# Four stacked residual layers on 8 cores: summing tanh from PSUM on VectorE, and chunks of 24 steps

### Which function is being tuned?

```python
x = x + _L0_cond_ref(x, ...)   # h' = tanh(x_t @ Wx.T + h @ Wh.T), h0 = cond; adds the h before each step
x = x + _L1_cond_ref(x, ...)   # u = a*(u - s) + (1-a)*(x_t @ W.T + s @ Vz); s = (u > 1); adds s
x = x + _L2_cond_ref(x, ...)   # 2 shared experts: (silu(x@w1.T) * (x@w3.T)) @ w2.T / 2
                               # 8 routed: gelu(x@w1.T) @ w2.T * gate, gates of the best 2 of 8
                               # by sigmoid([x, cond] @ W_router.T) + bias; the sum / 4
x = x + _L3_cond_ref(x, ...)   # conv of 32 taps in time (taps = cond), proj = conv @ Wp + bp,
                               # state = decay*state + dt*softplus(proj[:64])*(x @ Ws + bs),
                               # y = tanh(proj[64:])*state, out = y @ Wo + bo
return x
```

### What does the change do?

- ScalarE no longer writes tanh to a buffer h_rnn; it writes the high half and the copy in PSUM. The copy gets room for four steps in each of two banks, and VectorE adds it to x in two additions for every eight steps. GpSimd's addition of h_rnn goes. TensorE waits for these additions before it writes into the same bank.
- Chunks have 24 steps (96 tokens): 11 chunks, the first of 64 tokens, and the last of 96 in place of 64. Their pieces of work are laid over the slots at the same rate of tokens.
- The convolution's groups are (0,3), (3,5), (5,7) and four of one chunk each; the last group has 96 tokens in place of 192.
- GpSimd multiplies with the gates in a slot that lies a fixed number behind the chunk's router (before: two slots behind the product), and there are 8 buffers for the hidden layer in place of 6. VectorE does 4 steps of the gates to a slot for every chunk (before: 2, and 4 for the last two chunks).
- The output goes in 8 blocks (seven over all but the last group, one for the last group), 3 of which ScalarE copies out, before in 9, 4 of them by ScalarE.

```diff
@@ -47,7 +47,7 @@
-CHUNK_STEPS, EDGE_STEPS = P // B, 16
+CHUNK_STEPS, EDGE_STEPS = 24, 16
 CHUNK_ENDS = list(range(EDGE_STEPS, T, CHUNK_STEPS)) + [T]
@@ -55,7 +55,7 @@
 HID_BANKS = 3
-HIDS, SPLITS = 6, 6
+HIDS, SPLITS = 8, 6
@@ -101,11 +101,14 @@
 OUT_LAG, LATE_OUT_LAG = 4, 6
-FIRST_HIGH_AFTER, HIGH_AFTER, LOW_AFTER = 6, 3, 4
+HIGH_AFTER, LOW_AFTER = 3, 4
 LATE_HIGH_AFTER, LATE_LOW_AFTER = 4, 6
+GATES_AFTER, LATE_GATES_AFTER = 11, 9
 LAST_RATE = 3
-
+OUT_BLOCKS = 8
+
+H_TURNS = SPIKE_STEPS // 2
 WARM_STEPS = 10
@@ -161,19 +164,23 @@
-HIGH_AT = [at + (FIRST_HIGH_AFTER if SHARED_UNITS <= n < UNITS else HIGH_AFTER if n < LATE_UNIT else LATE_HIGH_AFTER) for n, at in enumerate(HIDDEN_AT)]
-LOW_AT = [min(at + (FIRST_HIGH_AFTER + 1 if SHARED_UNITS <= n < UNITS else LOW_AFTER if n < LATE_UNIT else LATE_LOW_AFTER), OUTPUT_AT[n] - 1) for n, at in enumerate(HIDDEN_AT)]
+
+GATED_AT = [max(at + 2, CHUNK_AT[n // UNITS] + (GATES_AFTER if n // UNITS < CHUNKS - 1 else LATE_GATES_AFTER)) for n, at in enumerate(HIDDEN_AT)]
+EVEN_AT = [at + 2 if n % UNITS < SHARED_UNITS else GATED_AT[n] for n, at in enumerate(HIDDEN_AT)]
+HIGH_AT = [min(at + (HIGH_AFTER if n < LATE_UNIT else LATE_HIGH_AFTER) - 2, OUTPUT_AT[n] - 2) for n, at in enumerate(EVEN_AT)]
+LOW_AT = [min(at + (LOW_AFTER if n < LATE_UNIT else LATE_LOW_AFTER) - 2, OUTPUT_AT[n] - 1) for n, at in enumerate(EVEN_AT)]
+assert all(a < b for a, b in zip(HIDDEN_AT, HIGH_AT)) and all(a <= b < c for a, b, c in zip(HIGH_AT, LOW_AT, OUTPUT_AT))
 X3_AT = [OUTPUT_AT[UNITS * c + UNITS - 1] for c in range(CHUNKS)]
-GROUPS = [(0, 2), (2, 4), (4, 5), (5, 6), (6, 7), (7, 9)]
+GROUPS = [(0, 3), (3, 5), (5, 7), (7, 8), (8, 9), (9, 10), (10, 11)]
 LAST_GROUP = len(GROUPS) - 1
-SUMMED_TAPS, SUMMED_EVERY = [13, 13, 11, 11, 11, 4], [2, 1, 1, 1, 1, 1]
+SUMMED_TAPS, SUMMED_EVERY = [13, 11, 11, 11, 11, 11, 4], [2, 1, 1, 1, 1, 1, 1]
@@ -186,7 +193,7 @@
-    each = 2 if c < CHUNKS - 2 else 4
+    each = 4
     return range(1 + each * (n - 2), min(GATE_OPS, 1 + each * (n - 1))) if n >= 2 else []
@@ -224,10 +231,10 @@
                 g += 1
-                late = sum(336 if n < UNITS * (CHUNKS - 1) else 187 for _, n, _ in moe_at(g)) or 600
+                late = sum(255 for _, n, _ in moe_at(g)) or 600
                 wide = [n for n in units_at(W1_AT, g - 2) + units_at(HIDDEN_AT, g - 2) if n % UNITS < SHARED_UNITS] + units_at(LOW_AT, g)
                 busy = sum(69 + 2 * CHUNK_TOKENS[n // UNITS] * 25 // 24 for n in wide)
-                busy += 335 * (g in X3_AT) + 170 * any(2 <= g - at - 1 <= GATE_OPS // 2 + 1 for at in CHUNK_AT)
+                busy += 335 * (g in X3_AT) + 640 * any(2 <= g - at - 1 <= GATE_OPS // 4 + 1 for at in CHUNK_AT)
                 room = min(room, cost) + (SLOT_ROOM if g < CHAIN_SLOTS else LATE_ROOM * late) - busy
@@ -329,7 +336,6 @@
         stream_split = [sb(f"stream_split{j}", [P, KD, TOKENS], F16) for j in range(2)]
-        h_rnn = sb("h_rnn", [P, KD, TOKENS])
         h_split = [sb(f"h_split{j}", [P, KD, TOKENS], F16) for j in range(2)]
@@ -377,14 +383,14 @@
         rnn_cols, spike_cols = KD * (WARM_TOK + RNN_TOK // 2), KD * (WARM_TOK + SPIKE_TOK)
-        h_exact = [b[:, rnn_cols:rnn_cols + KD * B].rearrange("p (k n) -> p k n", n=B) for b in rnn_bank]
+        h_exact = [b[:, rnn_cols:rnn_cols + H_TURNS * KD * B].rearrange("p (k s b) -> p k s b", k=KD, b=B) for b in rnn_bank]
         ps_logits, ps_cond = spike_bank[:, spike_cols:spike_cols + N_ROUTED], y_bank[:, 0:N_ROUTED]
         ps_last = view(hid_bank[0], 2 * P)
-        out_banks = [view(b, P) for b in (*rnn_bank, spike_bank, y_bank, *hid_bank[1:], dve_bank)]
+        out_banks = [view(b, 2 * P) for b in (*rnn_bank, spike_bank, y_bank, *hid_bank[1:], dve_bank)]
@@ -399,7 +405,7 @@
         rnn_sums, h_hi_done, h_ready, h_lo_done = sem("rnn_sums"), sem("h_hi_done"), sem("h_ready"), sem("h_lo_done")
-        h_exact_done = sem("h_exact_done")
+        x1_start = sem("x1_start")
         x1_done, x1_hi_done, x1_lo_done = sem("x1_done"), sem("x1_hi_done"), sem("x1_lo_done")
@@ -456,12 +462,16 @@
+        h_exact_of = lambda t: h_exact[(t - 1) % 2][:, :, t % SPIKE_STEPS // 2, :]
         both = lambda row: row[:].rearrange("p (k n) -> p k n", k=1).broadcast_to((P, KD, D))
-        RNN_READY, V_PREP, SPIKE_PREP = 4, 11, 14
+        RNN_READY, V_PREP, SPIKE_PREP = 3, 11, 14
         POST_COPIES = 4
-        COPIED = range(1, CHUNKS, 2)
+        CUTS = [round(j * HEAD.stop / (OUT_BLOCKS - 1)) // B * B for j in range(OUT_BLOCKS)] + [TOKENS]
+        out_block = lambda c: slice(CUTS[c], CUTS[c + 1])
+        out_size = lambda c: CUTS[c + 1] - CUTS[c]
+        COPIED = (1, 3, 5)
         added_before = lambda c: sum(d not in COPIED for d in range(c))
@@ -473,7 +483,9 @@
-        STORED = [(0, 3), (3, 5), (5, 7), (7, CHUNKS)]
+        STORED = [(0, 2), (2, 4), (4, 6), (6, OUT_BLOCKS)]
+
+        added_h = lambda t: 2 * (t // SPIKE_STEPS) + max(0, t % SPIKE_STEPS - (SPIKE_STEPS - 3))
...
@@ -542,6 +554,7 @@
                 wait(pe, h_hi_done, t)
+                wait(pe, x1_done, added_h(t - 1))
                 for mt in range(KD):
...
@@ -684,6 +697,7 @@
                             pe.wait_ge(x_lo_done, r + 1)
+                            pe.wait_ge(x1_done, added_h(g))
                             rnn_inputs(r, q)
...
@@ -764,8 +778,7 @@
                     nc.scalar.activation(h_split[0][:, :, step(g + 1)], at, ACT.Tanh, scale=1.0 / W_SCALE).then_inc(h_hi_done, 1)
-                    nc.scalar.activation(h_rnn[:, :, step(g + 1)], at, ACT.Tanh, scale=1.0 / W_SCALE).then_inc(h_ready, 1)
-                    nc.scalar.activation(h_exact[g % 2], at, ACT.Tanh, scale=1.0 / W_SCALE).then_inc(h_exact_done, 1)
+                    nc.scalar.activation(h_exact_of(g + 1), at, ACT.Tanh, scale=1.0 / W_SCALE).then_inc(h_ready, 1)
                 for j in pieces_at(g):
...
@@ -848,7 +861,6 @@
             nc.vector.tensor_copy(h_split[0][:, :, step(0)], cond).then_inc(cond_hi_done, 1)
-            nc.vector.tensor_copy(h_rnn[:, :, step(0)], cond).then_inc(rnn_ready, 1)
             dve.wait_ge(wh_hi_done, 1)
@@ -976,11 +988,19 @@
+            def add_h(j, odd):
+
+                first = 1 if j == 0 and not odd else 0
+                at = stream[:, :, in_stream(slice(j * SPIKE_TOK, (j + 1) * SPIKE_TOK))].rearrange("p k (s q b) -> p k s q b", q=2, b=B)[:, :, first:, odd, :]
+                if j == 0:
+                    dve.wait_ge(x_loaded, 16)
+                nc.vector.tensor_tensor(at, h_exact[(odd + 1) % 2][:, :, first:, :], at, ALU.add).then_inc(x1_done, 1)
+
             def add_out(c):
                 for kd in range(KD):
-                    at = stream[:, kd, in_stream(chunk(c))]
-                    nc.vector.scalar_tensor_tensor(at, out_banks[c % len(out_banks)][:, kd, 0:CHUNK_TOKENS[c]], out_bias[:, kd:kd + 1], at, ALU.add, ALU.add).then_inc(out_done, 1)
+                    at = stream[:, kd, in_stream(out_block(c))]
+                    nc.vector.scalar_tensor_tensor(at, out_banks[c % len(out_banks)][:, kd, 0:out_size(c)], out_bias[:, kd:kd + 1], at, ALU.add, ALU.add).then_inc(out_done, 1)
@@ -998,14 +1018,18 @@
-                    dve.wait_ge(h_exact_done, g + 1)
-                    nc.vector.tensor_tensor(h_split[1][:, :, step(g + 1)], h_exact[g % 2], h_split[0][:, :, step(g + 1)], ALU.subtract).then_inc(h_lo_done, 1)
+                    dve.wait_ge(h_ready, g + 1)
+                    nc.vector.tensor_tensor(h_split[1][:, :, step(g + 1)], h_exact_of(g + 1), h_split[0][:, :, step(g + 1)], ALU.subtract).then_inc(h_lo_done, 1)
+                    if (g + 1) % SPIKE_STEPS >= SPIKE_STEPS - 2:
+                        add_h((g + 1) // SPIKE_STEPS, (g + 1) % 2)
                 if 0 <= s < T:
                     nc.vector.tensor_tensor(v_split[1][:], v_in, v_split[0][:], ALU.subtract).then_inc(v_lo_done, 1)
+                if g == 0:
+                    nc.vector.tensor_tensor(stream[:, :, in_stream(step(0))], stream[:, :, in_stream(step(0))], cond, ALU.add).then_inc(x1_start, 1)
                 if g in W_SPIKE_AT:
...
@@ -1118,11 +1142,9 @@
                     at = stream[:, :, in_stream(cols)]
-                    pool.wait_ge(h_ready, SPIKE_STEPS * (j + 1) - 1)
                     if j == 0:
-                        pool.wait_ge(rnn_ready, RNN_READY)
-                    nc.gpsimd.tensor_tensor(at, at, h_rnn[:, :, cols], ALU.add).then_inc(x1_done, 1)
-                    pool.wait_ge(x1_done, j + 1)
+                        pool.wait_ge(x1_start, 1)
+                    pool.wait_ge(x1_done, 2 * (j + 1))
                     nc.gpsimd.tensor_copy(stream_split[0][:, :, cols], at).then_inc(x1_hi_done, 1)
@@ -1151,7 +1173,7 @@
                     nc.gpsimd.tensor_tensor(stream_split[1][:, :, cols], stream[:, :, in_stream(cols)], stream_split[0][:, :, cols], ALU.subtract).then_inc(x_lo_done, 1)
-                for n in units_at(HIDDEN_AT, g - 2):
+                for n in units_at(GATED_AT, g):
```

(14 more changed lines are left out.)

### What did one profiled run look like?

One profiled execution on the slowest core, in us unless ns is written; L12 is line 12 of the kernel. 1 busy time (PEld: TensorE's weight loads), 2 busy tenths in 40 slices (PEclk: granted clock), 3 DMA queues, 4 the chain that ended last, 5 costly groups with the idle time before them and its releaser, 6 DMA issues.

```text
span 391.5 us, 22267 instructions; the slowest of 8 cores (386.7 to 391.5 us)
## 1 busy us (share of the span) xinstructions
PE 353.6 (90%) x8918; PEld 336.8 (86%) x8918; DVE 307.4 (78%) x1713; ACT 229.7 (59%) x1247; POOL 229.7 (59%) x441
## 2 busy tenths in 40 slices
PE   1679978999799999999999989899999998979896
PEld 1568877999799999999999888789899997979795
DVE  2578698668356799986578799999788989998874
ACT  4457566546466465547655765566665573776805
POOL 0877658722452258448743687569544875896750
PEclk9999999999899999999999999999999999998899
DMA  7985400000200010011002000020002000110003
GB/s 182 310 282 170 120 4 30 6 4 21 40 5 3 19 44 5 4 22 40 3 5 54 7 5 4 4 56 7 2 6 57 4 4 4 56 30 3 3 2 107
DMA packets 6871, 16.99 MB, mean 43 GB/s; under 512 B 1776, under 2 KB 3056, under 8 KB 6768
## 3 DMA queue, kind: packets, MB, share of 16 engines
q1 hardware_dynamic: 6768, 15.57, 14.0%
HBM read 14.49 MB, written 1.08 MB: 40 GB/s over the span
## 4 chain that ended last, share of the span: by engine, by line
PE 64%; DVE 20%; issue 6%; POOL 3%; ACT 3%; DMA 2%; SPq 1%; DVEq 0%; POOLq 0%; ACTq 0%
PE rnn_bank L523 19%; PE hid_bank L523 18%; PE spike_bank L523 12%; PE y_bank L523 12%; DVE hid_lo L1047 4%; DVE dve_bank L967 3%; PE hid_bank L635 2%; DVE dve_bank L993 2%; DMA small<-small_w 2%; DVE w_split L1018 2%; DVE minus_kept L1005 1%; DVE h_split L1002 1%; DVE spikes L996 1%; DVE conv L967 1%; DVE act_g L1027 1%
## 5 line engine op out<-in xcount | busy, mean ns | idle before, releaser
L523 PE MATMUL rnn_bank<-h_split,wh_split 128*128 128x40 f16 (+3 forms) x3060 | 133.9, 182 | 20.8 <-DVE h_split L1002 11.4
L523 PEld LDWEIGHTS rnn_bank<-h_split,wh_split 128*128 128x128 f16 x3060 | 110.9, 98 | 31.8 <-DVE h_split L1002 15.2
L523 PE MATMUL hid_bank<-stream_split,w_split 128*128 128x128 f16 (+1 forms) x1728 | 119.8, 214 | 2.6 <-DVE act_g L1027 2.5
L766 ACT ACTIVATE h_split<-rnn_bank 128x8 f16<-128x8 f32 x255 | 45.4, 178 | 123.1 <-PE rnn_bank L523 121.6
L523 PEld LDWEIGHTS hid_bank<-stream_split,w_split 128*128 128x128 f16 x1728 | 92.9, 98 | 2.8 <-DVE act_g L1027 2.6
L523 PE MATMUL spike_bank<-spikes,v_split 128*128 128x40 f16 (+3 forms) x2040 | 91.8, 180 | 1.5 <-DVE spikes L996 1.4
L523 PE MATMUL y_bank<-hid_hi,w_split 128*128 128x128 f16 (+1 forms) x864 | 91.3, 215 | 1.5 <-DVE hid_lo L1047 0.8
L993 DVE TENSOR_TENSOR dve_bank<-spike_bank,minus_kept 128x8 f32<-128x8 f32 x256 | 43.6, 170 | 53.1 <-PE spike_bank L523 50.8
L1162 POOL TENSOR_TENSOR hid<-hid,gates_all 128x256 f32<-128x256 f32 (+1 forms) x72 | 59.4, 827 | 39.5 <-DMA gates_all<-gates_scratch 20.0
L1173 POOL TENSOR_TENSOR tap_sum<-tap_sum,tap_product 128x128 f32<-128x128 f32 (+2 forms) x114 | 65.3, 584 | 26.0 <-ACT tap_product L817 25.8
L523 PE MATMUL y_bank<-hid_lo,w_split 128*128 128x128 f16 (+1 forms) x432 | 75.2, 215 | 0.0
(11 more groups left out here) (145 smaller groups left out, 483.2 us busy)
## 6 DMA issues: line engine op xcount, KB each, us to landing
rows<-big_w SPq DMA_DIRECT2D x14, 512.0 KB, 7.1
gates_all<-gates_scratch SPq DMA_DIRECT2D x7, 512.0 KB, 4.8
stream<-x_t SPq DMA_DIRECT2D x1, 896.0 KB, 12.8
small<-small_w SPq DMA_DIRECT2D x1, 772.0 KB, 7.4
small<-small_w SPq DMA_DIRECT2D x1, 571.0 KB, 9.9
gates_all<-gates_scratch SPq DMA_DIRECT2D x2, 256.0 KB, 3.7
out_t<-stream SPq DMA_DIRECT2D x2, 256.0 KB, 2.5
out_t<-stream SPq DMA_DIRECT2D x1, 320.0 KB, 2.8
```

Source lines behind the costliest of these rows:

```text
L523: last = nc.tensor.matmul(out, w, v, start=first and j == 0, stop=j == len(pairs) - 1, skip_group_check=True)
L766: nc.scalar.activation(h_split[0][:, :, step(g + 1)], at, ACT.Tanh, scale=1.0 / W_SCALE).then_inc(h_hi_done, 1)
```

### How fast was the old version?

| | us |
|---|---|
| median of 3 runs | 391.77 |
| lowest, highest | 391.51, 394.12 |
| the profiled execution | 393.34 |
| its span on the slowest core | 391.5 |
| TensorE busy | 353.6 (90%) |
| VectorE busy | 307.4 (78%) |
| ScalarE busy | 229.7 (59%) |
| GpSimd busy | 229.7 (59%) |

### Faster or slower?

New time over old: 1.0691, so slower.

The changed kernel takes 419.22 us (median of 4 runs, 417.89 to 420.39), the kernel before 392.63 us in the same comparison: a ratio of 1.0691, 95% interval 1.0642 to 1.074. It is slower by 26.6 us; the forecast was 386 us. The profiled execution took 418.83 us (before: 393.34 us), and its slowest core has a span of 416.8 us (before: 391.5 us).

What follows compares the result with a forecast made beforehand. From about 200 us on TensorE and VectorE share the bound. 391.8 - 5 (tanh) - 2 (TensorE's idle time) - 3 (end) + 4 (VectorE's extra work) = 385.8 us; predicted 386 us, 379 to 394.

Steps and rivals of the forecast that it cites:

- the end: After the chain of steps: shorter folded taps on TensorE, beside 26 late VectorE taps (6 us) and the scan; 3 us gained.
- The folded taps: At the end on TensorE: 9.10 us at 192 columns, estimated 5.6 us at 96.
- The tanh sum: In the steps: one ScalarE tanh per step removed, each step's loop 0.17 us shorter where nothing else fills it; 5 us gained.
- Moving expert work into the steps: About 5 us of experts' work moves into the steps; TensorE's idle time takes 2 us, VectorE's extra work shows 4 us.
- The price of a product itself: Experts' products on TensorE: twelve take about 0.51 us for 96 tokens, so 11 chunks cost what 9 did.
- VectorE's load: VectorE's 24 us more delay spikes and low halves in late steps: 14 us unhidden, 396 us; slower by over 1% at 0.18.

### Why was the prediction wrong?

**The main cause.** The output waits for a long scan over the head, that is all tokens but those of the last group. The change makes the last group one chunk, so the head now ends with the last chunk but one, and that chunk's taps on VectorE were not done when the expert work ended: the group ahead of it is complete only at 371.6 us, 1.1 us after the last expert sum has ended, and this one's 42 taps (21 for each half of the features) take 9.6 us more. The scan starts at 393.4 us in place of 375.1. With this grouping alone put into the kernel before (old chunks, no tanh sum) the time rose from 391.5 to 412.0 us, by 20.5 us, where the whole change costs 26.6. The changed kernel with its last two chunks put back into one group took 411.4 us, and with the scan moved behind the late taps as well (the taps of the last group that VectorE can do only after the last expert sum) 400.4 us: 18.8 of 26.6 us come back by two edits at the end. Moving the scan alone gave 3.5 us. The order counts for more than it did before: a last chunk of 24 steps has 26 late taps where one of 16 steps had 10, and 22 of them stand behind a scan that has to wait, where 6 stood behind one that did not.

**The step that failed: the end.** The prediction took the end as folded taps on TensorE, shorter with 96 columns, beside 26 late taps on VectorE and the scan, and gave 3 us back. It priced the taps that VectorE still has to do for the last group (26 of 0.23 us, which held: 22 of them took 5.0 us behind the scan) and not those of the group before, nor what the scan needs ahead of it: the group's merge, its projection, ScalarE's softplus and GpSimd's two products. From the last expert sum to the last addition it measured 43.2 us (370.2 to 413.4) against 19.2 us before (369.1 to 388.3): 24 us more in place of 3 us less. The order was in the diff: the head's last projection now stands behind the last expert sum in the program, and stood ahead of it before.

**The clock, not in the sum at all.** In the changed kernel TensorE's granted clock was at its lower level (0.50, 1.2 GHz) while TensorE was busy 0.36 of 8 us, from 374 to 382 us. Under the folded taps it came back to 1.00 (2.4 GHz), and it fell again while TensorE waited 5.7 us for the late taps. The output then ran at 0.50 and took 11.8 us up to the last addition, before 7.5 us at 1.00: 4.3 us of the loss. Two kernels with the same output shapes tell the price of such a wait. With both edits at the end TensorE waited 0.9 us ahead of the output, the clock was 1.00 and the output took 6.6 us; with half of the taps of two late chunks left out as well, TensorE waited 3.1 us, the clock was 0.53 and the output took 11.4 us. The Trainium skill says in "TensorE: Matmul & The Clock Gate", section "Part 1: The HAM clock gate (the "warmup" mystery)", that a gate passes part of the clock's pulses by how busy the engine was recently; the falls with the waits of 5.7 and 3.1 us agree with it.

**The folded taps** (the taps of the last group that TensorE does through the projection's weights) were put at 5.6 us for 96 columns. They took 8.17 us, for the most part at the lower clock (0.57 from 385 to 393 us). The output did not wait for them: TensorE stood 5.7 us behind them until the late taps were done.

**The tanh sum: right in direction, too large.** 5 us were forecast for one tanh per step less on ScalarE, with VectorE adding tanh to x from PSUM. Put alone into the kernel before, it brought the time from 391.49 to 389.65 us, a ratio of 0.9943 (0.9919 to 0.9968), so 1.8 us. In the traces the last expert sum came at 364.3 in place of 369.1 us on the slowest core, 4.8 us sooner, and 3.5 us sooner by the median of the eight cores; of the kernel before, the traced execution took 393.34 us, more than the median. The gain was to come for the most part out of TensorE's wait for the low halves, 7.6 us before. With the tanh sum alone this wait was still 7.4 us, so that way is not borne out, and where the 1.8 us came from stays open. VectorE's additions of 0.18 us each, 64 of them, did not delay the steps.

**Moving expert work into the steps: too cheap.** With chunks of 24 steps, 2 us were to be won where TensorE idles and 4 us lost to VectorE, 2 us lost in all. With the tanh sum alone the last expert sum came at 364.3 us, with the whole change at 370.2: the new chunks and what goes with them cost about 6 us there (5.5 us by the median of the cores). Which of the two terms was off is not shown, since the two were not run apart. The last tanh came 14 us later (333.2 in place of 318.9), which fits work that used to lie behind the steps and now lies among them, 5 us of it by the forecast. The price of a product itself held: twelve of 96 columns were put at about 0.51 us and took 0.51 us. The Trainium skill gives, in "TensorE: Matmul & The Clock Gate", section "Back-to-back issue gap", N / 2.4 + 2.5 ns for a product of N columns by itself, 0.51 us for the twelve by estimate, and about 81 ns for one of 128 columns in a stream with weight loads. Here every product had its weight load, and twelve of 128 columns took 0.67 us, 56 ns each: the trace agrees with the first figure and not with the second.

**VectorE's load** was put at 24 us more, 12 of them for the additions of tanh; its busy time rose from 307.4 to 326.1 us, 19 us, and with the tanh sum alone it was 305.9 us. The prediction named this load as the way to a slower kernel, by spikes and low halves that come late for TensorE. The main loss did not come that way: TensorE's wait for the low halves fell from 7.6 to 5.2 us in the changed kernel. The last tanh did come 9.5 us later, but at the last expert sum only 1.1 us of that was left, and the loss is a queue of taps behind it.

**What stays open.** The kernel with both edits at the end is still 2% slower than before, about 10 us above the kernel with the tanh sum alone. Up to the last expert sum 6.8 us of it show on the slowest cores (371.1 against 364.3 us), 5.3 us between the medians of the cores. Chunks of 24 steps, the fixed slots for the gates and the 8 hidden buffers were never run apart, so which of them costs this is not shown. Nor is it shown whether a lighter end brings the rest back: with half the taps of two late chunks left out the time stayed, 401.3 us, as the output began 4.3 us sooner but ran at the lower clock.

### What carries over to other kernels?

When work at the end is cut into smaller groups, don't price the last group alone: write down which group the last long operation waits for, when that group's last input arrives, and how much of its work each engine still has in its queue then. An operation that waits for another engine (here the scan) belongs behind the work in its own queue that is ready (the late taps): that gave 11 us with the last two chunks in one group, 5 of them by the clock of the output, and 3.5 us with a last group of one chunk. And look at TensorE's waits ahead of a last burst of products twice, once as a wait and once as a slower burst: a wait of 3.1 us was followed by a burst that took 4.8 us longer.

### What did the runs show of the hardware?

With both edits at the end and half of the taps of two late chunks left out, TensorE was busy 4.58 of 7.6 us, the last 3.1 us of them a wait, and the output that followed ran at a granted clock of 0.53 in place of 1.00. The output took 4.8 us longer for it, more than the wait itself. Nor did the clock come back while the output ran: in the changed kernel TensorE was busy 12.84 of 12.9 us with the output's float32 products, and the granted clock was 0.50 over the whole stretch. Under the folded taps of the same kernel, float32 products too, it had come back: TensorE worked on them from 385.5 us on, and the clock was 0.50 up to 391 us and 1.00 from 392 us. With the new grouping alone in the kernel before, where these taps have 64 columns in place of 96, they took 9.6 us and the clock stayed at 0.50.
